# Layer 2 of a four-layer graph network reads a weighted incidence that layer 0 has stored, where it built one in each of its two convolutions

## The chip, the cores and the metric

One core of a Trainium2 chip runs the whole program. The metric is device microseconds of one execution. A core has TensorE (PE; its weight loads are shown apart as PEld), VectorE (DVE), ScalarE (ACT), GpSimd (POOL) and SyncE (SP), and 16 DMA engines.

## The reference, cut to what matters

6250 nodes with 64 features, 200,000 edges sorted by target `dst`, a weight per edge, and four layers in a row. What the change touches is layer 2's graph convolution, which runs twice, and layer 0, whose edge rounds now have a second product:

```python
# layer 0: gated messages over all edges
k = sigmoid(relu(concat(x[tgt], x[src]) @ cw1 + cb1) @ cw2 + cb2)
msg = k * sin(phases[src] - phases[tgt])
agg = segment_sum(msg, tgt)
# layer 2: gcn_conv, called twice with the same edges and weights
deg = segment_sum(ew, dst) + 1.0
dinv = rsqrt(deg)
norm = dinv[src] * ew * dinv[dst]
h = x @ W
agg = segment_sum(norm[:, None] * h[src], dst)
agg = agg + h * (1.0 / deg)[:, None]
# layer 3: two convolutions over the same edges, without edge weights
msg = (h_src @ W1 + h_src * h_dst @ W2) * norm[:, None]
agg = segment_sum(msg, dst)
```

## The kernel before, in words

Edges are cut into tiles of 128 (one edge a partition), four tiles (`J`) to a group, 392 groups (`NG`), four groups (`U`) to a turn. Since targets are sorted, a tile's targets lie in a narrow window of nodes. Node tables have 49 columns of 128 nodes (`NT`).

Edges reach the engines in two ways. In the first, GpSimd issues one indirect DMA per tile (line 572, four per group) that gathers the source rows, and TensorE multiplies the rows by a one-hot of the targets; VectorE adds the window into the sums (`E`). Layers 0 and 1 do this for all 392 groups. In the second, dense one, a tile has an incidence: a matrix from sources, written as 128 x 49, to the `win` targets of its window. It is a product of a one-hot of the source's low digit and a row that marks the high digit and target; the sum is then 49 products of the node table (128 nodes x 64) with the incidence, added up in PSUM, and an add of `win` columns per tile. Layer 3 does this for its dense part with a bf16 incidence without weights that layer 1's rounds build and store to HBM (`inc3`). It gathers the last 64 groups.

Layer 2 builds its incidence in each convolution (`sum_sources`). For each of 944 tiles, VectorE makes the 128 x 128 one-hot (L1714) and the marks times the edge weight (L1715, 147 to 343 columns), both f32; TensorE multiplies them (L1668); ScalarE copies the result out of PSUM (L1643); TensorE multiplies the table by it (L1687); VectorE adds the windows (L1729). 156 groups are gathered beside that (L1660, L1739, L1747). The round ends with a shift of the window columns (L1755 to L1573).

Layer 0's edge rounds (`layer0_edges`) are a loop of slots, one per group. Per group: VectorE makes the expander, a one-hot of 64 window nodes by 512 edges (L869); TensorE multiplies it by the window's gate terms, four f32 products (L843); VectorE adds the gathered gate terms, applies the relu and reduces (L896, L899, L903); ScalarE makes the gate (L825); VectorE makes a plain bf16 one-hot (L875) and the gated f32 one (L880, four instructions); TensorE multiplies the weights' parts by the plain one for the degrees (L851) and the gathered rows by the gated one (L854); VectorE adds both (L888, L890). A group passes through three slots, so each engine works on up to three groups in turn, in the order that the program writes. `Ring` semaphores let a buffer be one or two groups ahead. Layer 3 (`stored_sums`) has the same structure over batches: SP loads the stored incidence in two alternating buffers, TensorE multiplies (L2152, L2159) and gathers (L2175), VectorE adds one window after the other, each waiting for the one before (L2214), and reads the window bases eight at a time. A leftover pass (`leftover_sums`, from L2239 to L2285) follows it, at least once.

## Time and profile before

| | |
|---|---|
| median of 3 runs | 7622.08 us (7609.73 to 7639.22) |
| profiled execution, own time | 7613.77 us |
| its span | 7612.0 us |
| PE, PEld busy | 6107.2 us (80%), 4625.2 us (61%) |
| DVE busy | 4982.1 us (65%) |
| POOL busy | 4762.0 us (63%) |
| ACT busy | 1838.4 us (24%) |
| DMA | 743.63 MB, mean 98 GB/s |
| mean granted TensorE clock | 0.797 |

The span is a sequence of stages that share no work: layer 0's edge rounds from 171 to 2142 us, layer 1's from about 2290 to 4345, layer 2's two sums from 4424 to 5386 and 5489 to 6444, layer 3's two from 6578 to 7020 and 7104 to 7547, with node stages between. Busy shares of the whole span average over stages with different limits, so they are to be read by stage.

### The profile page before, as it was taken

What the parts mean: (1) busy time and instruction counts of PE and PEld (TensorE: products, weight loads), DVE (VectorE), ACT (ScalarE), POOL (GpSimd) and SP (SyncE); (2) the same over time, 40 slices, a digit from 0 to 9 for tenths busy, and PEclk for the clock granted to TensorE, in tenths of its full rate; (3) what the DMA queues carried; (4) which work ended last, traced back from release to release, by engine and by line L of the source; (5) the groups of instructions that cost most, each with busy time, mean ns of one, the idle gap of its engine ahead of it and who ended that gap; (6) DMA issues with size and microseconds to landing.
All of it is one profiled execution on the core that took longest, in us unless ns stands there. A gap on an engine that the chain in (4) does not pass through costs nothing. (4 is left out here: it accounts for less than half of the span.)

```text
span 7612.0 us, 169418 instructions
## 1 busy us (share of the span) xinstructions
PE 6107.2 (80%) x44804; PEld 4625.2 (61%) x44804; DVE 4982.1 (65%) x18456; ACT 1838.4 (24%) x5490; POOL 4762.0 (63%) x4919
## 2 busy tenths in 40 slices
PE   5888888888868888888888778887688887476676
PEld 3777777777745566556565556565366564365464
DVE  6666666666655666666665488887688886544444
ACT  2000000000013334445552233332233332100100
POOL 1777777777717777777777555676166673363462
PEclk9555555555558999999999889999799999688788
DMA  2444444344323444444453311111011111465574
GB/s 76 108 109 108 108 108 108 108 108 108 108 64 100 108 107 113 120 121 142 152 159 99 70 26 21 24 26 23 21 22 23 25 27 29 144 233 187 178 248 137
DMA packets 456485, 743.63 MB, mean 98 GB/s; under 512 B 226224, under 2 KB 260398, under 8 KB 451764
## 3 DMA queue, kind: packets, MB, share of 16 engines
q0 software_dynamic: 182016, 276.61, 16.5%
q1 hardware_dynamic: 262330, 370.90, 15.4%
q10 hardware_dynamic: 11808, 92.33, 3.0%
q8 instruction: 132, 2.16, 0.1%
q14 instruction: 199, 1.63, 0.1%
HBM read 624.33 MB, written 111.84 MB: 97 GB/s over the span
## 5 line engine op out<-in xcount | busy, mean ns | idle before, releaser
L572 POOL DMA_INDIRECT node_arrays<-tab,gather_ids x4376 | 4224.4, 965 | 1679.5 <-issue 1443.1
L1668 PE MATMUL bank<-node_arrays 128*128 128x147 f32 (+4 forms) x3776 | 1071.3, 401 | 211.3 <-DVE node_arrays L1715 191.4
L1668 PEld LDWEIGHTS bank<-node_arrays 128*128 128x128 f32 x3776 | 615.9, 199 | 574.4 <-DVE node_arrays L1715 398.4
L1643 ACT COPY node_arrays<-bank 128x147 f32<-128x147 f32 (+4 forms) x1888 | 639.5, 358 | 860.6 <-PE bank L1668 845.1
L843 PE MATMUL bank<-node_arrays 64*128 64x64 f32 x3136 | 771.1, 424 | 16.5 <-DVE node_arrays L869 16.3
L1715 DVE TENSOR_SCALAR node_arrays<-iota_free,near_tile_columns 128x147 f32<-128x147 f32 (+4 forms) x1888 | 779.2, 413 | 0.7
L854 PE MATMUL bank<-onehot,node_arrays 128*128 128x64 f32 x3136 | 772.4, 428 | 0.0
L1358 PEld LDWEIGHTS bank<-identity,node_arrays 128*80 128x80 f32 x3136 | 388.6, 161 | 577.5 <-DMA node_arrays<-tab,gather_ids 496.9
L843 PEld LDWEIGHTS bank<-node_arrays 64*128 64x128 f32 x3136 | 697.5, 325 | 62.8 <-DVE node_arrays L869 16.8
L572 POOL DMA_INDIRECT edge_weights<-tab,gather_ids x512 | 483.0, 943 | 374.9 <-issue 286.7
L854 PEld LDWEIGHTS bank<-onehot,node_arrays 128*128 128x128 f32 x3136 | 698.5, 328 | 26.2
L1383 DVE TENSOR_SCALAR node_arrays<-node_arrays,window_node_ids 64x512 f32<-64x512 int32 x392 | 203.7, 520 | 773.8 <-PE bank L1358 398.8
L1358 PE MATMUL bank<-identity,node_arrays 128*80 128x128 f32 x3136 | 462.7, 295 | 264.2 <-DMA node_arrays<-tab,gather_ids 262.9
L2152 PE MATMUL bank<-node_arrays 128*128 128x224 bf16 (+2 forms) x3332 | 394.3, 285 | 231.2 <-DVE node_arrays L2214 188.0
L2214 DVE TENSOR_TENSOR node_arrays<-node_arrays,bank 128x7 f32 (+2 forms) x1792 | 293.6, 164 | 427.4 <-DVE node_arrays L2214 129.0
L825 ACT ACTIVATE gates<-gate_inputs,w_cb 128x4 f32<-128x4 f32 x392 | 116.6, 297 | 1814.8 <-DVE gate_inputs L903 1814.8
L1714 DVE TENSOR_SCALAR node_arrays<-iota_free,near_tile_columns 128x128 f32<-128x128 f32 x1888 | 542.9, 288 | 14.3 <-PE bank L1668 3.0
L896 DVE TENSOR_TENSOR node_arrays<-bank,node_arrays 128x256 f32<-128x256 f32 x392 | 166.4, 425 | 551.4 <-issue 285.4
L2152 PEld LDWEIGHTS bank<-node_arrays 128*128 128x128 bf16 x3332 | 321.8, 109 | 296.2 <-DVE node_arrays L2214 146.1
L1729 DVE TENSOR_TENSOR node_arrays<-node_arrays,bank 128x3 f32 (+4 forms) x1888 | 272.4, 144 | 316.0 <-PE bank L1687 172.7
L1687 PE MATMUL bank<-node_arrays 128*64 128x96 f32 (+2 forms) x8624 | 464.6, 251 | 0.0
L1280 ACT CAST node_arrays<-bank 128x343 bf16<-128x343 f32 (+2 forms) x896 | 452.7, 540 | 23.4 <-PE bank L1321 20.7
(261 smaller groups left out, 9264.5 us busy)
## 6 DMA issues: line engine op xcount, KB each, us to landing
node_arrays<-in_dst_rows SPq DMA_DIRECT2D x784, 128.0 KB, 3.0
node_arrays<-tab,gather_ids POOLq DMA_INDIRECT x4376
node_arrays<-inc SPq DMA_DIRECT2D x28, 1400.0 KB
node_arrays<-inc SPq DMA_DIRECT2D x28, 1344.0 KB
node_arrays<-inc SPq DMA_DIRECT2D x16, 1800.0 KB
inc<-node_arrays ACTq DMA_DIRECT2D x16, 1764.0 KB
node_arrays<-inc SPq DMA_DIRECT2D x16, 1728.0 KB
node_arrays<-in_ea_T SPq DMA_DIRECT2D x392, 64.0 KB
```

The costliest lines, as they stand in the source:

```text
L572: nc.gpsimd.indirect_dma_start(rows[:, u * J + j, :], None, table, bass.IndirectOffsetOnAxis(ap=m.idx[:, u, j:j + 1], axis=0)).then_inc(ga ...
L843: last = nc.tensor.matmul(z[:, j * D:(j + 1) * D], ot[:, g.b, j * P:(j + 1) * P], win[:, g.b, :], start=True, stop=True)
L854: last = nc.tensor.matmul(m.ps[2 + g.b][:, 0:WIN], rows[:, g.u * J + j, 0:2 * D], m.onehot[:, g.b, j, :], start=(j == 0), stop=(j == J - 1))
L1280: kept.inc(nc.scalar.copy(unit(g, g.half, g.u * s.per_group + j), build_banks[j % 2][:, 0:s.width].rearrange("p (t c) -> p t c", c=s.win)))
L1358: last = nc.tensor.matmul(z[:, j * P:(j + 1) * P], rows[:, g.u * J + j, :], m.ident[:], start=False, stop=(j == J - 1))
L1643: kept.inc(nc.scalar.copy(buf.inc(d)[:, :, k * win:(k + 1) * win], inc_banks[d.mod(j, 4)][:, 0:width].rearrange("p (t c) -> p t c", c=win)))
L1668: made.inc(nc.tensor.matmul(inc_banks[new.mod(j, 4)][:, 0:width], buf.row1[:, b, :], buf.mark[:, b, 0:width], start=True, stop=True))
L1687: last = nc.tensor.matmul(m.ps[2 + old.half][half, 0:old.steps.cols], buf.table[:, t, :], buf.inc(old)[:, t, :], start=(t < 2), stop=(t >= ...
L1714: nc.vector.tensor_scalar(buf.row1[:, b, :], m.iota[:, 0:P], lo, None, ALU.is_equal)
L1715: marks.inc(nc.vector.tensor_scalar(buf.mark[:, b, 0:width], m.iota[:, 0:width], combo, weight, ALU.is_equal, ALU.mult))
L2152: last = nc.tensor.matmul(out, buf.table[:, t, 0:2 * D], inc[part][:, :, k, :], start=(t == 0), stop=(t == NT - 1), skip_group_check=True)
L2214: sums.inc(nc.vector.tensor_tensor(m.E[:, ds(bases[k % 8], win)], m.E[:, ds(bases[k % 8], win)], m.ps[2 + old.h][:, k * win:(k + 1) * win] ...
```

## The change

Layer 0's edge rounds now build, for the first 1176 tiles (three in every group's slot: slot g builds tiles 3g to 3g+2), an f32 incidence with the edge weights in it and store it (`inc2`). Each tile's product is three bf16 products: the one-hot of the low digit times one of three bf16 parts of the weight (L1036, one VectorE instruction per tile over 3 x 128), by bf16 marks (L1040, `win` x 49 = 147 to 392 columns). ScalarE copies it from PSUM (L952) and issues the store of six tiles (L956). The low digits and columns are made in layer 0's node stage (`WeightedColumns`), and the window's gate terms are there split into three bf16 parts, so that the gate product is twelve bf16 products (L992) for four f32 ones. ScalarE takes over the gated one-hot (L966).

Layer 2 (`weighted_sums`) loads the stored incidence in 70 batches of 24 or 12 tiles, with two buffers, and gathers the last 98 groups (156 before); TensorE has 49 products per batch (L1789). There is no shift at the end of a round; a leftover pass follows, as in layer 3. In layer 3's sums (`stored_sums`) VectorE reads 16 window bases at a time, starts a batch by reading them ahead of the wait for the product, adds the gathered groups first, and waits on a semaphore that counts within the batch.

```diff
+PER_GROUP = 3
+TURN_TILES = 2 * U * PER_GROUP
+UNIT_TILES = 2 * PER_GROUP
...
-    for turns, dense, win in ((6, 8, 3), (3, 6, 4), (3, 5, 5), (7, 4, 6), (3, 3, 7)):
+    for turns, win, per in ((14, 3, 2), (8, 4, 2), (6, 5, 2), (8, 6, 4), (4, 7, 4), (9, 8, 4)):
...
 def layer0_nodes(nc, m, w, ins, dr):
+                if rest := columns.part(nc, step, c):
+                    rest.then_inc(rest_set, 1)
...
+            columns.keep(nc, step).then_inc(columns_kept, 1)
+            for _, tiles in HALVES:
+                left = ab3[:, tiles, D:P]
+                for k in range(3):
+                    to = parts[:, tiles, k, :]
+                    step(nc.vector.tensor_copy(to, left))
+                    if k < 2:
+                        step(nc.vector.tensor_tensor(left, left, to, ALU.subtract))
...
 def layer0_edges(nc, m, w, ins, dr, rounds):
+                def keep_tiles(g):
...
+                        kept.inc(nc.scalar.copy(whole[:, :, k * s.win:(k + 1) * s.win],
+                                                build_banks[j][:, 0:s.width].rearrange("p (t c) -> p t c", c=s.win)))
+                    if g.u % 2:
+                        kept.done(act, tile(g, PER_GROUP - 1))
+                        act.dma_start(dr["inc2"][:, ds((g.turn - 2 * s.turn0) * (2 * s.unit) + (s.at0 + b * s.unit), s.unit)],
+                                      unit[:, b, 0:s.unit]).then_inc(stored[b], 16)
...
                         for j in range(J):
-                            last = nc.tensor.matmul(z[:, j * D:(j + 1) * D], ot[:, g.b, j * P:(j + 1) * P],
-                                                    win[:, g.b, :], start=True, stop=True)
+                            for k in range(3):
+                                last = nc.tensor.matmul(z[:, j * D:(j + 1) * D], ot[:, g.b, j * P:(j + 1) * P],
+                                                        win[:, g.b, k * D:(k + 1) * D], start=(k == 0), stop=(k == 2))
                         z_set.inc(last)
+                    if g := at(3):
+                        marked.done(pe, g.g)
+                        for j in range(PER_GROUP):
+                            kept.done(pe, tile(g, j), PER_GROUP)
+                            for k in range(3):
+                                last = nc.tensor.matmul(build_banks[j][:, 0:g.stretch.width], scaled[g.b][:, j, k, :],
+                                                        mark[:, g.b, j, 0:g.stretch.width], start=(k == 0), stop=(k == 2))
+                            made.inc(last)
...
+                    for j in range(PER_GROUP):
+                        nc.vector.scalar_tensor_tensor(
+                            out=scaled[g.b][:, j], in0=bc(ids.unsqueeze(1), [P, 3, P]), scalar=lo[:, j:j + 1],
+                            in1=bc(near_w[:, g.half, first + j, :].unsqueeze(2), [P, 3, P]), op0=ALU.is_equal, op1=ALU.mult)
+                    for j in range(PER_GROUP):
+                        last = nc.vector.tensor_scalar(mark[:, g.b, j, 0:s.width], m.iota16[:, 0:s.width],
+                                                       combo[:, j:j + 1], None, ALU.is_equal)
...
+def weighted_sums(nc, m, dr, name):
...
+                used.done(sp, n.b, 2)
+                sp.dma_start(incidence(n), dr["inc2"][:, ds(n.n * size + s.at0, size)]).then_inc(landed[n.h], 16)
...
-            sum_sources(nc, m, dr, rounds2, f"l2e{conv}")
+            weighted_sums(nc, m, dr, f"l2e{conv}")
+            leftover_sums(nc, m, dr, f"l2r{conv}", left_turns2, left_rounds2, WeightedBuffers(m).rows, m.ew)
             layer2_out(nc, m, w, dr, conv)
```

The order of VectorE in one slot of layer 0's loop, before (L875 is the plain one-hot, L880 the gated one, L888 and L890 the adds; `l0e_` is the stage, so `l0e_segments` counts finished groups of L854):

```order
L875 TENSOR_TENSOR node_arrays<-bank,near_columns 128x256 [waits l0e_segments,l0e_gate]
L880 TENSOR_SCALAR onehot<-bank,near_columns,gates 128x64 x4
L617 ISA
L617 TENSOR_LOAD window_base
L888 ISA [waits l0e_added,l0e_segments]
L888 TENSOR_TENSOR node_arrays<-node_arrays,bank 4x64
L890 ISA
L890 TENSOR_TENSOR node_arrays<-node_arrays,bank 128x64
```

and now (L1052 the plain one-hot, L1036 the weighted one-hots, L1040 the marks, L1061 and L1063 the adds):

```order
L1052 ISA [waits l0e_segments]
L1052 TENSOR_TENSOR node_arrays<-bank,target_in_window 128x256
L520 ISA
L1036 SCALAR_TENSOR_TENSOR node_arrays<-bank,near_tile_columns 128x384 [waits l0e_incidence_psum]
L1036 SCALAR_TENSOR_TENSOR node_arrays<-bank,near_tile_columns 128x384 x2
L1040 TENSOR_SCALAR node_arrays<-iota_free,near_tile_columns 128x245 x3
L623 REGISTER_ALU
L623 TENSOR_LOAD window_base
L1061 ISA [waits l0e_added,l0e_segments]
L1061 TENSOR_TENSOR node_arrays<-node_arrays,bank 4x64
L1063 ISA
L1063 TENSOR_TENSOR node_arrays<-node_arrays,bank 128x64
```

Four instructions of 64 columns have left the slot, and six, three of 384 elements and three of 245 columns, stand between the one-hot and the adds; they wait for the products of two groups before.

The order of TensorE in one slot of layer 0, before (L843 the gate products, L851 the degrees, L854 the gathered rows):

```order
L843 MATMUL bank<-node_arrays 128x64 [waits l0e_gate_sum,l0e_window_in0,l0e_expander]
L843 MATMUL bank<-node_arrays 128x64 x3
L851 MATMUL bank<-node_arrays 4x64 [waits gathered1,l0e_onehot]
L851 MATMUL bank<-node_arrays 4x64 x3
L854 MATMUL bank<-onehot,node_arrays 128x64 x4
```

and now (L992 the gate products, L1000 the incidences, L1007 the degrees, L1013 the rows):

```order
L992 MATMUL bank<-node_arrays 128x64 [waits l0e_gate_sum,l0e_window_in1,l0e_expander]
L992 MATMUL bank<-node_arrays 128x64 x11
L1000 MATMUL bank<-node_arrays 128x147 [waits l0e_incidence,l0e_marks]
L1000 MATMUL bank<-node_arrays 128x147 x2
L1000 MATMUL bank<-node_arrays 128x147 [waits l0e_incidence]
L1000 MATMUL bank<-node_arrays 128x147 x2
L1000 MATMUL bank<-node_arrays 128x147 [waits l0e_incidence]
L1000 MATMUL bank<-node_arrays 128x147 x2
L1007 MATMUL bank<-node_arrays 4x64 [waits l0e_added,l0e_plain_onehot]
L1007 MATMUL bank<-node_arrays 4x64 x3
L1013 MATMUL bank<-onehot,node_arrays 128x64 [waits gathered2,l0e_onehot]
L1013 MATMUL bank<-onehot,node_arrays 128x64 x3
```

Nine products of 147 to 392 columns, for the group that is one slot further on, have moved in between the gate products and the degrees, and the gathered rows now wait for ScalarE's one-hot.

The order of TensorE in layer 2, before (L1687 the table's products, L1668 the incidences, L1660 the gathered rows):

```order
L1668 MATMUL bank<-node_arrays 128x147 [waits l2e0_incidence,l2e0_marks]
L514 REGISTER_ALU
L1660 MATMUL bank<-onehot,node_arrays 64x64 [waits gathered3,l2e0_added,l2e0_onehot]
L1660 MATMUL bank<-onehot,node_arrays 64x64 x3
L514 REGISTER_ALU [waits l2e0_incidence]
L1687 MATMUL bank<-node_arrays 64x96 [waits l2e0_summed]
L1687 MATMUL bank<-node_arrays 64x96 x11
L514 REGISTER_ALU
L1668 MATMUL bank<-node_arrays 128x147 [waits l2e0_incidence,l2e0_marks]
```

and now (L1789 the table's products, L1796 the gathered rows; the semaphore names are numbers reused from earlier stages):

```order
L1789 MATMUL bank<-node_arrays 64x72 [waits setup_hT_stored]
L1789 MATMUL bank<-node_arrays 64x72 x48
L1796 MATMUL bank<-onehot,node_arrays 64x64 [waits gathered2,setup_ln_var,setup_h_turned]
L1796 MATMUL bank<-onehot,node_arrays 64x64 x3
L1796 MATMUL bank<-onehot,node_arrays 64x64 [waits gathered3,setup_ln_var,setup_h_turned]
L1796 MATMUL bank<-onehot,node_arrays 64x64 x3
```

The incidences have left TensorE's row; a batch's 49 products stand in one run, with the gathered groups behind.

## Rows read from the trace of the kernel before

**Rows 1.** Table of stretches (start:end, length, busy per engine, clock, DMA share, GB/s).
```profile
core 0: us, PE busy (x) PEld busy (x) DVE busy (x) ACT busy (x) POOL busy (x), PEclk, DMA share, GB/s
0.00:168.00 168.00, 87.68 (x248) 49.15 (x248) 119.02 (x179) 42.04 (x82) 12.20 (x10) 0.97 0.29 73
171.00:2142.00 1971.00, 1730.75 (x7840) 1519.04 (x7840) 1343.59 (x4410) 152.13 (x790) 1482.18 (x1568) 0.50 0.40 108
4424.00:5386.00 962.00, 816.84 (x7440) 576.30 (x7440) 769.51 (x3818) 336.45 (x1103) 596.69 (x620) 0.95 0.12 22
5489.00:6444.00 955.00, 809.81 (x7440) 572.29 (x7440) 768.99 (x3815) 336.43 (x1103) 593.27 (x620) 0.96 0.12 22
6578.00:7020.00 442.00, 313.90 (x3844) 272.37 (x3844) 184.82 (x1024) 12.84 (x68) 241.48 (x256) 0.88 0.67 229
6580.00:6600.00 20.00, 13.15 (x143) 11.68 (x145) 2.24 (x10) 0.58 (x3) 15.10 (x16) 0.78 1.03 380
```

**Rows 2.** Groups of instructions by form, 600 to 1600 us (layer 0's edge rounds).
```profile
L572 POOL DMA_INDIRECT node_arrays<-tab,gather_ids x801 | 757.0, 945 | 243.9 <-issue 242.4 <-PE bank L854 1.5
L843 PE MATMUL bank<-node_arrays 64*128 64x64 f32 x1603 | 394.3, 424 | 0.0
L854 PE MATMUL bank<-onehot,node_arrays 128*128 128x64 f32 x1600 | 394.1, 428 | 0.0
...
L880 DVE TENSOR_SCALAR onehot<-bank,near_columns,gates 128x64 f32<-128x64 f32 x800 | 217.6, 332 | 0.0
L851 PE MATMUL bank<-node_arrays 128*4 128x64 bf16 x800 | 127.5, 212 | 116.4 <-DVE node_arrays L890 59.1 <-DVE onehot L880 53.0
...
L896 DVE TENSOR_TENSOR node_arrays<-bank,node_arrays 128x256 f32<-128x256 f32 x200 | 84.9, 425 | 278.4 <-issue 143.4 <-DMA node_arrays<-tab,gather_ids 135.1
...
L607 DVE COPY near_columns<-target_in_window 128x16 f32 x50 | 13.0, 259 | 4.6
```

**Rows 3.** The same view, 2500 to 4100 us (layer 1's edge rounds).
```profile
L572 POOL DMA_INDIRECT node_arrays<-tab,gather_ids x1231 | 1225.1, 995 | 375.5 <-issue 329.2 <-PE bank L1358 24.4 <-ACT gather_ids L591 21.9
...
L1394 DVE TENSOR_TENSOR onehot_src<-bank,node_arrays 128x512 bf16<-128x512 f32 x308 | 207.3, 673 | 0.0
...
L1400 DVE TENSOR_SCALAR node_arrays<-iota_free,near_columns 128x343 bf16<-128x343 f16 x552 | 135.5, 305 | 0.0
...
L1400 DVE TENSOR_SCALAR node_arrays<-iota_free,near_columns 128x490 bf16<-128x490 f16 x352 | 103.0, 351 | 0.0
```

**Rows 4.** Instructions in order of time, end of layer 2's first sums.
```profile
5371.76 4.86 PE L1687 MATMUL bank<-node_arrays 128*64 128x84 f32 x124
5373.95 0.77 DVE L1729 TENSOR_TENSOR node_arrays<-node_arrays,bank 128x7 f32 x3 [5.99 <-PE bank L1687]
...
5385.76 0.48 DVE L1755 TENSOR_SCALAR target_in_window<-target_in_window 128x624 f32<-128x624 f32 x1
...
5395.28 0.65 DVE L1573 TENSOR_SCALAR node_arrays<-node_arrays 128x944 f32<-128x944 f32 x1
```

**Rows 5.** Instructions in order of time, layer 3's sums.
```profile
6806.58 2.29 DVE L2214 TENSOR_TENSOR node_arrays<-node_arrays,bank 128x7 f32 x8 [2.90 <-PE bank L2152]
```

**Rows 6.** Groups of instructions by form, 6578 to 7020 us (layer 3's first sums).
```profile
L2195 DVE TENSOR_TENSOR onehot<-bank,edge_weights 128x256 f32<-128x256 f32 x64 | 24.5, 420 | 21.5 <-PE bank L2175 15.7 <-issue 4.7
L2206 DVE TENSOR_TENSOR node_arrays<-node_arrays,bank 64x64 f32 x64 | 13.7, 213 | 22.5 <-issue 15.9 <-DVE node_arrays L2206 4.1 <-DVE node_arrays L2214 0.8
```

**Rows 7.** In order of time, two bursts of TensorE at a granted clock of 0.50.
```profile
2132.72 0.37 PE L851 MATMUL bank<-node_arrays 128*4 128x64 bf16 x4 [1.40 <-DVE onehot L880]
...
6584.45 4.62 PE L2152 MATMUL bank<-node_arrays 128*128 128x224 bf16 x25 [21.84 <-DMA node_arrays<-inc]
```

**Rows 8.** Groups by form, 2147 to 2205 us: VectorE with PSUM and a pointer operand.
```profile
L977 DVE SCALAR_TENSOR_TENSOR node_arrays<-bank,w_fb,node_arrays 64x512 f32<-64x512 f32 x11 | 8.3, 756 | 8.5 <-PE bank L1011 8.4
```

**Rows 9.** In order of time, the leftover pass that ends layer 3's first sums.
```profile
7018.01 2.32 DVE L2214 TENSOR_TENSOR node_arrays<-node_arrays,bank 128x10 f32 x8 [0.61 <-DVE node_arrays L2214]
...
7038.43 0.35 DVE L2285 TENSOR_SCALAR window_base<-window_base 1x392 int32<-1x392 int32 x1
```

**Rows 10.** Groups by form, 0 to 168 us (layer 0's node stage).
```profile
L637 DVE CAST node_arrays<-node_arrays 128x1568 bf16<-128x1568 f32 x3 | 10.2, 3384 | 0.1
```

More of the change, by code:

```diff
@@ L1175, in items @@
         return at
-    for first, last, known in TURN_RANGES:
+    for first, last, known in ranges:
         for u in range(per):
@@ new lines, with __init__, tile @@
+class WeightedBuffers:
+    def __init__(self, m):
+        self.inc, = m.carve(m.AD, [(P, 2, WEIGHTED_BATCH)])
+        n = NG - WEIGHTED_LATE
+        self.rows, self.late, self.late_base = m.carve(m.C, [(P, U * J, D), (P, n, J), (P, n)])
+        self.table = m.TAB
+class WeightedBatch:
+    def __init__(self, step, i, k):
+        self.step, self.i, self.k, self.h = step, i, k, k % 2
+        turns2 = i - step.turn0 // 2
+        self.n = turns2 * step.per + k
+        self.b = self.n + step.batch0
+        gathers = U // step.per
+        self.groups = [WeightedGroup(i, u) for u in range(k * gathers, (k + 1) * gathers)]
+    def tile(self, n):
+        return self.n * self.step.batch + (self.step.tile0 + n)
```

770 lines of the change are left out of this document (404 added, 366 removed).

## The prediction, made before the changed kernel ran

> **What bounds the kernel now.** I read the table of stretches first, because the stages share no work and each has its own limit. In layer 0's edge rounds [rows 1] TensorE is busy 1731 of 1971 us, VectorE 1344, GpSimd 1482, and the granted clock is 0.50, the lower of its two levels, throughout. The busiest engine is not the bound. The groups by form [rows 2] show 801 gathers in 1000 us, 1.25 us each, with only 1.5 us of waiting for another engine: four gathers make a pitch of 5.00 us per group, and 392 groups the 1960 us. VectorE's row L896 is idle 278.4 us before it per 200 groups, 1.39 us each, "issue" and gathered rows: that is its slack, so it needs 5.00 - 1.39 - 0.08 (other idle) = 3.53 us per group. TensorE needs 1.97 (L843), 1.97 (L854) and 0.64 (L851), 4.58 at the low clock.
>
> Layer 2's sums last 962 and 955 us [rows 1], with TensorE busy 85% and VectorE 80% at a clock of 0.95, DMA at 0.12 of its time. The stage is bound by building the incidences. Layer 3's sums (442 us) do what layer 2's will do: they load it, at 229 GB/s on the mean and 380 at the start [rows 1].
>
> **Layer 2.** Its incidence has 1176 tiles x win x 49 = 296,352 f32 columns (turns times win is 252, over 49 turns; 24 tiles a turn), 151.7 MB per convolution. The limits of a batch:
> - VectorE, 24 tiles: an add costs 0.257 us at best (three in 0.77 [rows 4]) and 0.287 (eight in 2.29 [rows 5]); I take 0.27, so 6.5. Two reads of bases, 0.61 each [rows 9], 1.2. Two gathered groups: two one-hot instructions of 0.42 (as L2195 [rows 6]) and a wait of some 0.2 each, 2.1, and two late adds of 0.21 + 0.35 [rows 6], 1.1. With 0.2 for the hand-over, 11.1. With 12 tiles and one group: 5.7.
> - GpSimd: 5.0 per group, so 10.0 and 5.0.
> - DMA: 380 GB/s less the 0.12 share that gathers took [rows 1] is 334. A batch of 72, 84, 96, 120 columns (x 49 x 512 B) is 1.81, 2.11, 2.41, 3.01 MB: 5.4, 6.3, 7.2, 9.0 us.
> - TensorE: 124 instructions (62 products of 84 columns) in 4.86 us [rows 4], so 49 products take 3.8, and 5.5 at 120; a gathered group adds under 1. Not the bound at the higher clock.
> So 28 batches of 24 at 11.1 (VectorE, 311 us), and the 42 of 12 at the load's time and about 0.6 of hand-over between two buffers that are never both free: 16 x 6.2 + 8 x 6.9 + 18 x 7.8 = 295. Add 6 us to the first batch's landing (layer 3 [rows 7] starts 6.5 us after its load is issued at 6578) and 6 at the end: 618 us. The shift at the end goes (5385.8 to 5395.9 [rows 4], 10 us), and a leftover pass comes (7020.3 to 7038.8 [rows 9], 19 us with the barrier). Per convolution 958.5 - 618 - 9 = 331.5; two, **-663 us**. Bounds of the 618: 560, if loads and adds overlap wholly at the best rates, to 720, if the loads run at layer 3's mean of 229 GB/s (662 us) and the first batches stay bound by VectorE. Lower clock on TensorE would make the product 7.7 us at 84 columns and is inside the 720.
>
> **Layer 0's edge rounds.** Per group:
> - VectorE loses L880, 1.09, and L607's share, 0.07 [rows 2]. It gains three one-hots of 3 x 128. The nearest rows without a pointer operand are 256 elements in 0.425 [rows 2] and 512 in 0.673 [rows 3], 0.55 for 384; the same shape of instruction with a pointer and 512 elements takes 0.756 [rows 8], 0.08 more. I take 0.60 (0.55 to 0.63): 1.80. Three marks in 16-bit: L1400 is busy 135.5/552 = 0.245 at 343 columns and 0.293 at 490 [rows 3], so 0.215 at the mean width of 252: 0.65 (0.54 at 147 columns, 0.78 at 392). Three near copies per four groups, 0.26 each [rows 2]: 0.20. In all 3.53 - 1.16 + 1.80 + 0.65 + 0.20 = 5.02.
> - GpSimd issues what it did. In layer 1, where 16-bit marks, a bf16 incidence and its stores run beside the gathers, 1231 gathers took 1600 us [rows 3]: 1.30 each, 5.20 per group, with means of 995 ns for 945.
> - TensorE: twelve small bf16 products for L843, nine of 252 columns, the rest as it was. At the lower clock 25 products of 224 columns took 4.62 us [rows 7], 0.825 ns a column with the loads hidden, so nine are 1.87; a 64-column product is 0.093 (four in 0.37 [rows 7]) to 0.159 (127.5/800 [rows 2]), say 0.126, twelve 1.51. Sum 1.51 + 1.87 + 1.97 + 0.64 = 5.99; about half, 3.0, at the higher clock.
> - ScalarE: 3 x 0.4 of copies, four one-hots of some 0.25, gate and ids 0.5: under 3.3, hidden.
> - DMA: 151.7 MB more over 2000 us is 76 GB/s, a fifth of 380, on a share of 0.40. Hidden.
> Which clock? In [rows 1] it is 0.50 with PE 88% busy in products of 64 columns, and after 4.6 us of back-to-back 128x128 bf16 products [rows 7] layer 3 runs on at 0.88. The builds are of that kind, and grow from 147 to 392 columns; I expect the higher clock most of the time from the second or third width on. With GpSimd at 5.20 and VectorE at 5.02, two orders that meet at every slot, and some groups at 5.5 to 6 from TensorE, I take 5.40, +0.40 x 392 = **+157 us**; 5.1 (+39) to 6.0 (+392).
>
> The Trainium skill speaks against the marks (SBUF — State Buffer, "SBUF: two separate sides"): a VectorE instruction in a two-port mode locks GpSimd out of a port that both share, and GpSimd then cannot write the descriptors of its DMAs. The longer gathers of [rows 3] beside 16-bit marks agree. This rule's own result is among the rivals.
>
> **The rest.** Layer 0's node stage, where VectorE is busy 119 of 168 us [rows 1]: about 20 instructions over 1176 to 1568 columns for digits and columns, 13 to 15 us; six copies to bf16 and four subtractions over 1536 or 1600 elements, at L637's 1.9 us undisturbed (the mean of 3.4 [rows 10] has one stretched) and 1.8, 18 us. **+33** (20 to 45). The last stores drain, **+5**. Layer 3: 112 reads of bases per convolution (896 windows by eight), 0.61 each [rows 9], become 34 at a batch's start, partly behind the wait for the product, and 22 within. VectorE's sum there was 896 x 0.287 + 68 + 64 x 0.98 = 388 of 442 us, so most of it counts until GpSimd's 64 groups x 5.0 = 320 bound: 30 each, **-60** (0 to -90).
>
> Sum: 157 + 33 + 5 - 60 - 663 = -528. From the profiled execution's own 7613.8 that is 7086. The median of the runs shown is 7622.1, 8 us higher, so I say **7095**.
>
> **Rivals.**
> 1. TensorE stays at the lower clock all through layer 0: pitch 5.99, +388 for +157, so 7325. For it: 0.50 with PE 88% busy. Against: the builds are full-array. Chance 0.14.
> 2. The loads bound layer 2 at layer 3's mean rate: 700 for 618, twice, +164: 7260. For it: 229 GB/s there. Against: VectorE bounded that stage, not the loads. Chance 0.12.
> 3. The port lock in full: each marks' 0.215 us delays a gather, 5.00 + 0.65 = 5.65, +255 for +157: 7193. For it the 995 ns; against, that layer 1 with four such marks of 0.25 lost 0.20, not 1.0. Chance 0.10. The rule named above is this one.
> 4. Slower than before: at the lower clock the loads of layer 0's bf16 products are not hidden. A load is then 0.159 - 64 x 0.000825 = 0.106; twelve at 0.159 and nine at 0.314 make 1.91 + 2.83 + 2.61 = 7.35, +921 for +157: 7860. It turns the change to a loss from a pitch of 5.00 + (528 + 157)/392 = 6.75. Against it: [rows 7]'s 25 products hid theirs. Chance 0.03.
> 5. The change doesn't do what it says: were a tile's targets wider than its window, a convolution would have 196 leftover passes of 19 us. The widths are set for this edge list, and one pass is what I expect. Chance 0.01, slower.
>
> The forecast, 7095, has 0.60; its own range is 6930 to 7230, from the low ends of all terms taken half way and the high ends likewise. With rivals 1 to 3 the range for 8 in 10 is 6930 to 7340. A measurement of this kernel tells about 0.5% (38 us) from no change; faster by more has 0.95, within it 0.01, slower 0.04.
>
> **What would show it.** Layer 0's stretch of some 2120 us, gathers at 1.35 us each, L1036 at 0.60 and L1040 at 0.2 us; a clock well above 0.50 there. Layer 2's sums of 618 us each, with some 11 us per batch at first and DMA above 250 GB/s later. Layer 3's near 410. It is wrong if layer 0's pitch is above 6, if layer 2's sums last over 720, or if their VectorE waits mostly for loads in the first 28 batches.

## The result, and the profile after

The changed kernel takes 7151.18 us (median of 4 runs, 7137.85 to 7167.4), the kernel before 7630.65 (4 runs): a ratio of 0.9375, 95% interval 0.9357 to 0.9393. The profiled execution took 7144.57 us, its span 7142.8. The forecast was 7095, range 6930 to 7340.

The page of the changed kernel: busy time of each engine with its share of the span and its instructions, then the costliest groups of GpSimd and VectorE.

```profile
PE 5323.4 (75%) x50340; PEld 4102.1 (57%) x50340; DVE 4449.4 (62%) x14708; ACT 1931.1 (27%) x6234; POOL 4382.2 (61%) x4479
...
L578 POOL DMA_INDIRECT node_arrays<-tab,gather_ids x3920 | 3828.2, 977 | 1689.5 <-issue 1444.7
...
L1833 DVE TENSOR_TENSOR node_arrays<-node_arrays,bank 128x3 f32 (+5 forms) x2352 | 377.2, 160 | 539.0 <-issue 103.0
```

The last line is layer 2's new row of adds: 377 us of work with 539 us of idle time ahead of it. The table of stretches (columns as in [rows 1]): layer 0's edge rounds, its early and its late part, layer 2's two sums, the first batches of the first sums and their rest, then layer 3's two sums.

```profile
194.00:2197.00 2003.00, 1704.97 (x12882) 1303.06 (x12882) 1767.95 (x5374) 869.07 (x3513) 1519.38 (x1562) 0.61 0.60 182
300.00:1000.00 700.00, 602.62 (x4553) 509.12 (x4553) 609.45 (x1898) 277.42 (x1242) 531.84 (x552) 0.50 0.55 157
1400.00:2150.00 750.00, 612.61 (x4794) 411.89 (x4792) 672.96 (x1994) 356.35 (x1306) 572.66 (x582) 0.76 0.66 209
4506.00:5196.00 690.00, 417.24 (x7644) 408.69 (x7644) 290.44 (x1466) 18.95 (x98) 374.07 (x392) 0.78 0.65 240
5300.00:5985.00 685.00, 402.53 (x7649) 392.54 (x7649) 293.10 (x1475) 20.49 (x107) 375.83 (x394) 0.80 0.66 243
4520.00:4870.00 350.00, 182.42 (x3047) 178.34 (x3046) 154.82 (x790) 10.44 (x54) 207.37 (x217) 0.74 0.54 194
4890.00:5190.00 300.00, 216.97 (x4283) 213.07 (x4281) 123.11 (x614) 7.54 (x39) 144.44 (x152) 0.82 0.79 297
6118.00:6540.00 422.00, 306.03 (x3746) 263.98 (x3746) 177.76 (x980) 12.85 (x68) 242.12 (x256) 0.88 0.70 240
6630.00:7078.00 448.00, 318.71 (x3844) 274.89 (x3844) 189.46 (x1027) 15.66 (x69) 242.16 (x256) 0.87 0.67 227
```

Against [rows 1] layer 0 has VectorE at 88% for 68%, and its DMA at 182 GB/s for 108; layer 2's sums need half of TensorE's time and two fifths of VectorE's. To split the difference without a choice of borders I take instructions that both kernels have (first and last of a line, from the trace):

| stretch | before | after | difference | forecast |
|---|---|---|---|---|
| start to layer 0's first gate sum (L903, now L1076) | 180.7 | 193.4 | +13 | +33 |
| to the last gate sum: the edge rounds | 1956.4 | 2003.5 | +47 | +157 |
| to layer 1's first gate one-hot (L1392, now L1565) | 164.8 | 179.6 | +15 | +5 |
| layer 1's rounds | 2020.9 | 2027.9 | +7 | 0 |
| to layer 3's first window add (L2214, now L2308): layer 2 | 2275.5 | 1735.0 | -541 | -663 |
| layer 3, to its last window add | 948.9 | 937.9 | -11 | -60 |
| to the end | 64.8 | 65.5 | +1 | 0 |
| sum | 7612.0 | 7142.8 | -469 | -528 |

So the result lies 56 us above the forecast as the sum of misses of both signs: layer 0 cost 110 us less than I gave it (and its node stage 20), layer 2 gave 122 less and layer 3 some 49 less. The experiments look for the reason of each. All their expectations are written against the changed kernel. Most of them were timed once, so their stages are compared and not their totals; the profiles in which a stage has the same code tell how far it moves by itself: layer 0's rounds 1992.9 to 2003.5 us (nine profiles), layer 2 from its first window add to its last 1454.8 to 1468.7 (five), layer 3 935.4 to 941.5 (eleven).

### The profile page after: what moved, and what is told of

It reads as the page before. It is cut to its first block and busy times, and to the rows that moved or that the text cites. A ratio compares the mean times of both kernels' runs of the same rounds, so it can differ in the third digit from the quotient of the medians.

```text
span 7142.8 us, 170601 instructions
## 1 busy us (share of the span) xinstructions
PE 5323.4 (75%) x50340; PEld 4102.1 (57%) x50340; DVE 4449.4 (62%) x14708; ACT 1931.1 (27%) x6234; POOL 4382.2 (61%) x4479
## 5 line engine op out<-in xcount | busy, mean ns | idle before, releaser
L578 POOL DMA_INDIRECT node_arrays<-tab,gather_ids x3920 | 3828.2, 977 | 1689.5 <-issue 1444.7
L1000 PE MATMUL bank<-node_arrays 128*128 128x147 bf16 (+5 forms) x3528 | 710.3, 377 | 255.5 <-ACT node_arrays L952 248.1
L1789 PE MATMUL bank<-node_arrays 128*64 128x72 f32 (+3 forms) x13720 | 698.9, 271 | 192.9 <-DMA node_arrays<-inc 161.0
L1789 PEld LDWEIGHTS bank<-node_arrays 128*64 128x64 f32 x13720 | 675.0, 164 | 202.0 <-DMA node_arrays<-inc 89.7
L1013 PE MATMUL bank<-onehot,node_arrays 128*128 128x64 f32 x3136 | 665.9, 382 | 43.1 <-ACT onehot L966 37.2
L1000 PEld LDWEIGHTS bank<-node_arrays 128*128 128x128 bf16 x3528 | 412.6, 133 | 435.9 <-ACT node_arrays L952 248.0
L1013 PEld LDWEIGHTS bank<-onehot,node_arrays 128*128 128x128 f32 x3136 | 599.1, 285 | 90.4 <-ACT onehot L966 54.4
L1036 DVE SCALAR_TENSOR_TENSOR node_arrays<-bank,near_tile_columns 128x384 bf16<-128x384 f32 x1176 | 648.4, 603 | 3.4
L2308 DVE TENSOR_TENSOR node_arrays<-node_arrays,bank 128x7 f32 (+2 forms) x1792 | 293.9, 164 | 326.8 <-issue 55.3
L2240 PEld LDWEIGHTS bank<-node_arrays 128*128 128x128 bf16 x3332 | 320.6, 109 | 282.5 <-DVE node_arrays L2308 132.3
L1517 PE MATMUL bank<-w_w_m,node_arrays 96*128 96x64 f32 x3136 | 459.5, 292 | 3.4 <-ACT node_arrays L1475 0.7
L1528 PE MATMUL bank<-node_arrays 96*80 96x512 f32 x784 | 429.8, 631 | 36.8 <-DMA node_arrays<-in_ea_T 34.4
L966 ACT ACTIVATE onehot<-node_arrays,gates 128x64 f32<-128x64 bf16 x1568 | 417.9, 344 | 119.7 <-ACT node_arrays L952 109.7
L1796 PE MATMUL bank<-onehot,node_arrays 128*64 128x64 f32 x1568 | 161.1, 274 | 356.9 <-issue 190.5
L1517 PEld LDWEIGHTS bank<-w_w_m,node_arrays 96*128 96x128 f32 x3136 | 404.2, 202 | 35.2 <-ACT node_arrays L1475 8.8
```

The source lines that it names most:

```text
L578: nc.gpsimd.indirect_dma_start(rows[:, u * J + j, :], None, table, bass.IndirectOffsetOnAxis(ap=m.idx[:, u, j:j + 1], axis=0)).then_inc(ga ...
L966: last = nc.scalar.activation(m.onehot[:, g.b, j, :], oh1[:, g.b, j, :], ACT.Copy, scale=m.kgate[:, g.b, j:j + 1])
L1000: last = nc.tensor.matmul(build_banks[j][:, 0:g.stretch.width], scaled[g.b][:, j, k, :], mark[:, g.b, j, 0:g.stretch.width], start=(k == 0 ...
L1013: last = nc.tensor.matmul(m.ps[2 + g.b][:, 0:WIN], rows[:, g.u * J + j, 0:2 * D], m.onehot[:, g.b, j, :], start=(j == 0), stop=(j == J - 1))
L1036: nc.vector.scalar_tensor_tensor(out=scaled[g.b][:, j], in0=bc(ids.unsqueeze(1), [P, 3, P]), scalar=lo[:, j:j + 1], in1=bc(near_w[:, g.hal ...
L1517: last = nc.tensor.matmul(m.ps[2 + g.b][:, j * D:(j + 1) * D], m1[:, g.b, j * P:(j + 1) * P], w["w_m2"][:], start=True, stop=True)
```

## Experiments

**Layer 0: what sets the pitch of 5.12 us.** GpSimd's gathers in the changed kernel, then without the marks, with every mark made twice, and with every store made twice. The first:

```diff
-                    for j in range(PER_GROUP):
-                        last = nc.vector.tensor_scalar(mark[:, g.b, j, 0:s.width], m.iota16[:, 0:s.width],
-                                                       combo[:, j:j + 1], None, ALU.is_equal)
```

> Leaves out: layer 0's marks (L1040); the marks' buffer holds zeros, so layer 2's stored incidence is all zero and the output is not the reference's. In the changed kernel layer 0's edge rounds last 2014 us, 5.14 per group, and a gather is busy 965 to 985 ns, against 945 in the kernel before. Port theory: the 16-bit marks lengthen the gathers; without them a gather returns to 945 to 950 ns, the pitch to 5.00 to 5.03 and the stretch to 1960 to 1975 us. Store theory: the incidence's stores lengthen them; the gathers stay at 965 to 985 ns and the stretch at 1995 to 2014 us. VectorE theory: its 4.53 us busy per group set the pitch; then too the stretch falls to about 1965, but a gather stays at 965 ns or more.

The second adds this ahead of the marks, into a dead buffer:

```diff
+                    for j in range(PER_GROUP):
+                        nc.vector.tensor_scalar(twice[:, g.b, j, 0:min(s.width, 256)], m.iota16[...], combo[:, j:j + 1],
+                                                None, ALU.is_equal)
```

> Every mark of layer 0 is made twice, once into a dead buffer (at most 256 columns wide there): three more 16-bit marks per group, some 0.80 us of VectorE. VectorE was busy 4.53 us per group, so with them 5.33. If VectorE has only the gaps that the trace shows before L1069 (0.5 us, which are slack), the pitch becomes 5.35 to 5.50 and the edge rounds 2100 to 2160 us, VectorE-bound. Port theory: a gather grows by as much again as it did, to 990 to 1025 ns. Store theory: a gather stays at 965 to 985 ns.

The third sends each unit also to a region that nothing reads:

```diff
+                        act.dma_start(dr["inc4"][:, ds(... the same place ...)], unit[:, b, 0:s.unit]).then_inc(stored[b], 16)
```

> Layer 0 stores every unit of its incidence a second time, into a region that nothing reads: 76 GB/s more beside the rounds. Gathers are busy 945 ns in the kernel before, 971 in the changed one, 954 without the marks and 1000 with the marks made twice. If the remaining 9 ns are the stores' doing, gathers become 980 and the edge rounds (2003 us from the first gate sum to the last) grow by 10 to 20 us. If a stored byte costs as much as a mark does, gathers become 995 and the rounds grow by 45 us. If stores cost nothing, 971 ns and 2000 to 2006 us.

A kernel that stored only one part in 49 of each unit, to test the stores from the other side, gave no time.

Groups by form on GpSimd, 300 to 1900 us. The changed kernel:

```profile
L578 POOL DMA_INDIRECT node_arrays<-tab,gather_ids x1255 | 1218.1, 971 | 382.6 <-issue 377.1 <-ACT gather_ids L597 4.6 <-PE bank L1013 0.9
```

Without the marks:

```profile
L578 POOL DMA_INDIRECT node_arrays<-tab,gather_ids x1273 | 1213.8, 954 | 387.7 <-issue 382.3 <-ACT gather_ids L597 4.0 <-PE bank L1016 1.5
```

The marks made twice:

```profile
L578 POOL DMA_INDIRECT node_arrays<-tab,gather_ids x1227 | 1227.2, 1000 | 373.9 <-issue 370.5 <-ACT gather_ids L597 1.8 <-PE bank L1014 1.5
```

The stores made twice:

```profile
L578 POOL DMA_INDIRECT node_arrays<-tab,gather_ids x1257 | 1216.3, 968 | 384.6 <-issue 382.2 <-ACT gather_ids L597 1.8 <-PE bank L1015 0.6
```

The x gives the pitch (1600 us by x/4): 5.10, 5.03, 5.22, 5.09 us per group, and the times from the first to the last gate sum follow it: 2003.5, 1974.2, 2050.3 and 1999.7 us. In all four the gap before a gather is 0.30 us of "issue" and next to nothing is waited for on another engine: GpSimd sets the pace, and a gather's length is what moves. Its mean goes 954, 971, 1000 ns with no marks, one set and two, and does not move with the stores, which raised the DMA traffic of this stretch from 177 to 246 GB/s. The store theory falls, and the VectorE theory with it. The marks cost 17 and 29 ns in the mean of a gather, 0.07 and 0.12 us per group for sets of marks that keep VectorE busy 0.67 and 0.63 us. With the marks doubled VectorE is busy 1546.9 of the 1600 us, yet the pitch is 5.22, not the 5.35 to 5.50 that a sum of its instructions had given.

The mean hides what happens. The same gathers with least/median/greatest ns, in the kernel before, without the marks, in the changed kernel and with the marks twice:

```profile
L572 POOL DMA_INDIRECT node_arrays<-tab,gather_ids x1281: 942/946/968, 300.3 to 1899.7; - x183
L578 POOL DMA_INDIRECT node_arrays<-tab,gather_ids x1273: 942/946/1212, 299.5 to 1899.8; - x182
L578 POOL DMA_INDIRECT node_arrays<-tab,gather_ids x1255: 945/949/1585, 300.2 to 1899.6; - x180
L578 POOL DMA_INDIRECT node_arrays<-tab,gather_ids x1227: 942/946/1911, 299.4 to 1899.3; - x176
```

The usual gather takes 946 to 949 ns in all four, and some take longer, by up to 0.96 us. Over 975 ns are none of the gathers in the kernel before, 84 without the marks, 230 in the changed kernel and 399 with the marks twice. Of these, all 84, all 230 and 396 ran at the same time as a mark or as the expander (L1048), VectorE's two kinds of instruction that read and write without PSUM and give bf16; in the changed kernel no gather that met neither of them, whatever else VectorE did, took over 972 ns. That also gives the 9 ns between 945 [rows 2] and 954 a source: the expander's output is bf16 now and was f32 before, and without the marks it is the expander alone that the 84 long gathers meet. In the kernel before, 321 gathers met the f32 expander and none was longer than 968 ns. No run changed the expander by itself. So the port theory stands as far as its pattern goes: but for 3 gathers of the run with the marks twice, only a meeting with such an instruction made a gather long.

The Trainium skill (SBUF — State Buffer, "SBUF: two separate sides") has the loser of the shared port blocked for the whole of the other's instruction. The trace agrees with a block of that size: the longest gather of the changed kernel lost 0.64 us beside three marks of 0.30 each. That 0.67 us of marks per group cost only 0.07 is not because a block is short: of the 749 gathers that met a mark or the expander, 519 took their usual time.

**Layer 2: where 13.33 us per batch go.** VectorE in order of time, one batch of 24 tiles (start, busy time, line, what it waited for in brackets). A row that is merged says how many instructions it holds.

```profile
4599.48 0.42 DVE L1813 TENSOR_TENSOR onehot<-bank,node_arrays 128x256 f32<-128x256 f32 x1 [0.99 <-PE bank L1796]
4600.05 0.42 DVE L1818 TENSOR_TENSOR onehot<-onehot,edge_weights 128x256 f32<-128x256 f32 x1
4600.39 0.42 DVE L1813 TENSOR_TENSOR onehot<-bank,node_arrays 128x256 f32<-128x256 f32 x1
4600.95 0.43 DVE L1818 TENSOR_TENSOR onehot<-onehot,edge_weights 128x256 f32<-128x256 f32 x1
4602.33 3.47 DVE L1833 TENSOR_TENSOR node_arrays<-node_arrays,bank 128x3 f32 x12 [0.95 <-issue]
4606.77 0.76 DVE L1833 TENSOR_TENSOR node_arrays<-node_arrays,bank 128x3 f32 x3 [0.97 <-DVE node_arrays L1833]
4607.79 2.56 DVE L1833 TENSOR_TENSOR node_arrays<-node_arrays,bank 128x3 f32 x9 [0.26 <-DVE node_arrays L1833]
4611.25 0.21 DVE L1840 TENSOR_TENSOR node_arrays<-node_arrays,bank 64x64 f32 x1 [0.90 <-DVE node_arrays L1833]
4611.68 0.21 DVE L1840 TENSOR_TENSOR node_arrays<-node_arrays,bank 64x64 f32 x1 [0.21 <-DVE node_arrays L1840]
4612.82 0.42 DVE L1813 TENSOR_TENSOR onehot<-bank,node_arrays 128x256 f32<-128x256 f32 x1 [0.92 <-PE bank L1796]
```

From the first row to the last, 13.34 us (the mean of the 28 batches is 13.3), nothing of it a wait for a load: about 7.0 of adds, 2.8 in three idle stretches of 0.90 to 0.97, 1.9 of one-hots, 0.6 of late adds, and 0.92 to 0.99 for TensorE's late product. Those three stretches hold the reads of bases into VectorE's registers, which are not counted as busy but have rows of their own: count, least/median/greatest ns. In the changed kernel, first batches of layer 2:

```profile
L623 DVEq TENSOR_LOAD <-tile_window_base x57: 846/851/873, 4520.9 to 4889.9; - x57
L623 DVEq TENSOR_LOAD <-window_base x28: 533/536/586, 4529.9 to 4887.9; - x28
```

Twelve bases take 0.85 us and two take 0.54. Layer 3's reads of eight, in the kernel before:

```profile
L617 DVEq TENSOR_LOAD <-tile_window_base x112: 592/598/617, 6597.5 to 7017.3; - x112
```

And of sixteen, in the changed one:

```profile
L623 DVEq TENSOR_LOAD <-tile_window_base x55: 1096/1102/1134, 6135.6 to 6544.0; - x55
```

A read has only some 0.10 us of fixed price that a longer one saves: 0.60, 0.85 and 1.10 for 8, 12 and 16. The first test of it takes six at a time, `window_bases(nc, v, m.tile_i, old.tile(k), 6)` at every sixth tile:

> Layer 2's window bases are read six at a time in place of twelve: two more reads in each of the 28 batches of 24 tiles, one more in each of the 42 of 12. Today a batch of 24 takes 13.33 us, one of 12 with windows of 6 takes 6.65, the sums 685. Theory of a fixed price, 0.75 us per read (idle of 0.95 less the usual gap between two adds) whatever its length: 14.8 and 7.4 us, sums about 740. Theory of a price per base (eight took 0.61): a read of six costs half of one of twelve, so 13.3 to 13.6 and 6.7, sums 685 to 695.

It came out far above both theories: 7348.0 us, and layer 2 from its first window add to its last 1669 us for 1457, 106 per convolution. 98 more reads there made it 1.08 us for each. A read of six took 0.82 or 1.41 us, in turn: at the twelfth bases 0.82, at the sixth 1.41. So the place of the start matters. The next kernel puts a gathered group's base behind those of its twelve tiles and reads 13 at once, and thereby starts at multiples of 13:

```diff
-                places = window_bases(nc, v, m.tile_i, old.tile(0), 12)
...
+                        places = window_bases(nc, v, m.tile_i, g.q * 13, 13)
```

> In layer 2 the base of a gathered group lies beside the bases of its twelve tiles, so that one read of 13 fetches both; the late add comes ahead of its twelve tiles. The traces have reads of 1, 2, 8, 12 and 16 bases at 0.32, 0.54, 0.60, 0.85 and 1.10 us, and reads of six, which often start off a multiple of eight or twelve, at 0.80 to 1.45. If a base costs 0.06 us wherever the read starts: 0.92 per read, layer 2 from its first window add to its last 1457 us becomes 1400 to 1425. If the place at which a read starts decides: up to 1.5 us per read, and 1457 becomes 1460 to 1520.

And the same with 16 places for each 13:

```diff
-                        places = window_bases(nc, v, m.tile_i, g.q * 13, 13)
+                        places = window_bases(nc, v, m.tile_i, g.q * 16, 13)
```

> The same as joined_bases, but each group of 13 bases starts at a multiple of sixteen, not of thirteen. There a read took 1.10 us where its start was a multiple of four bases and 2.95 elsewhere, and a read of six 0.82 and 1.41. If the start decides, all reads now take 1.10: 2.20 per batch of 24 for the 2.24 of three reads, 1.10 per batch of 12 for 1.17; with the order of the late adds as in late_first, layer 2 lasts 1420 to 1440 us from its first window add to its last (1457 in the changed kernel, 1633 in joined_bases), and the kernel 20 to 35 us less than the changed one. If 13 itself is a bad length: 1600 or more.

The reads in the first sums of layer 2, at a stride of 13:

```profile
L623 DVEq TENSOR_LOAD <-tile_window_base x98: 1094/2948/2997, 4515.0 to 5262.8; - x98
```

At a stride of 16:

```profile
L623 DVEq TENSOR_LOAD <-tile_window_base x100: 1087/1094/1157, 4516.1 to 5298.8; - x100
```

Layer 2 took 1633 us with stride 13 (7315.46 in all), beyond both expectations, and 1431 with stride 16 (7118.11), as expected. The start decides: of the 98 reads at a stride of 13, the 25 whose start is a multiple of four took 1.09 to 1.12 us and the other 73 took 2.94 to 3.00. From a multiple of four, each whole four of bases costs about 0.25 us and each single one 0.22; from elsewhere every base is a single, 13 x 0.227 = 2.95. Two of two (0.54) and the sixes (a four and two singles 0.82, six singles 1.41) fit it. With the start right, a joint read costs what the two reads did (1.10 for 0.85 + 0.32 or half of 0.54), and what is left of the gain is that of the order of the late adds, tried by itself below. The Trainium skill (Runtime: NRT & Kernel Launch, "Instruction fetch mechanics") puts a register loaded from HBM at some 200 ns each even in bulk; these reads come from SBUF; the singles come near it at 0.227, and reads by aligned fours, at 0.06 a base, do not.

**Layer 3's sums as they were.** The old code of the sums, all else as in the changed kernel:

> The changed kernel with layer 3's sums as they were before: bases read eight at a time, and every add on the old ring. The forecast gave the new form 30 us per convolution. In the traces a read of sixteen bases takes 1.10 us and one of eight 0.60, so 56 pairs save only 5 to 6 us per convolution: from layer 3's first window add to its last 938 us become 945 to 955. By the forecast's reason they would become 998.

From the first window add to the last 947.6 us for 937.9 (935.4 to 941.5 with the new code). The new form is worth some 5 us per convolution, as 56 reads of 1.10 for 112 of 0.60 say, not 30.

**Layer 2: three edits.** First the order, late adds ahead of the window adds:

```diff
+                bases = window_bases(nc, v, m.base_i, old.groups[0].q + WEIGHTED_LATE, len(old.groups))
+                for g, base in zip(old.groups, bases): ... late add ...
                 places = window_bases(nc, v, m.tile_i, old.tile(0), 12)
                 ... window adds ...
-                bases = window_bases(nc, v, m.base_i, old.groups[0].q + WEIGHTED_LATE, len(old.groups))
-                for g, base in zip(old.groups, bases): ... late add ...
```

> Layer 2's sums add the gathered groups' rows ahead of the windows of their batch, not behind them. In the changed kernel a batch of 24 tiles takes 13.33 us: adds 7.0, two reads of twelve bases at 0.85, one of two at 0.54, one-hots 2.0, late adds 0.6, and 0.95 in which VectorE waits for TensorE's late products (L1796), which themselves wait for the late adds. Theory of that ring: the 0.95 goes, 12.4 per batch, the sums 685 to 655 us, the kernel 50 to 60 us shorter (0.7 to 0.8%). Rival: the 0.95 hides the read of bases or is only moved (VectorE then waits for the late product ahead of the window adds): no change, within 10 us.

Then the scaling of the gathered one-hots on ScalarE:

```diff
 # ScalarE
+                        for j in range(J):
+                            last = nc.scalar.activation(m.onehot[:, g.b, j, :], m.onehot[:, g.b, j, :], ACT.Copy,
+                                                        scale=m.ew[:, ds(g.tile_at(j), 1)])
+                        oh.inc(last)
 # VectorE
-                        oh.inc(nc.vector.tensor_tensor(m.onehot[:, g.b], m.onehot[:, g.b],
-                                                       bc(m.ew[:, g.tiles()].unsqueeze(2), [P, J, WIN]), ALU.mult))
```

> In layer 2's sums ScalarE, idle there, scales the gathered groups' one-hots (four instructions of about 0.34 us each), and VectorE only makes them plain. VectorE loses 98 instructions of 0.43 us and the gap behind each, 0.57 in all: 1.14 per batch of 24 tiles, 0.57 in the batches of 12 that VectorE bounds. Theory that VectorE alone bounds the 28 first batches: 13.33 to 12.2, sums 685 to 645, the kernel 65 to 85 us shorter. Rival, GpSimd and the loads bound behind it: less than 30 us.

Then the loads, in two pieces with places of their own:

```diff
-                used.done(sp, n.b, 2)
-                sp.dma_start(incidence(n), dr["inc2"][:, ds(n.n * size + s.at0, size)]).then_inc(landed[n.h], 16)
+                for part, at in enumerate(pieces):
+                    used.done(sp, 2 * n.b + part, 4)
+                    sp.dma_start(incidence(n, part), source[:, :, at, :]).then_inc(landed[n.h][part], 16)
```

> Layer 2's loads of the incidence come in two pieces with a semaphore each, as in layer 3, so that a piece's place is loaded again while the other is multiplied. Now the last 18 batches (96 columns, 2.35 MB) take 8.5 us each at 277 GB/s. Theory that the hand-over of a whole buffer costs there: 340 GB/s, 6.9 to 7.5 us each, 18 to 28 us per convolution, 35 to 55 in all. Rival, the loads already run at what the transfers give: no change, within 15 us. Nothing changes in the first 28 batches by either.

And all of them:

> The three edits of layer 2's sums together: late adds ahead, ScalarE scales the one-hots, loads in two pieces. If their gains add up: a batch of 24 tiles at 11.2 us, the last 18 at 7.2, the sums 685 to 590 us, the kernel 170 to 200 us shorter than the changed kernel, near 6965. If GpSimd (5.0 us per gathered group, so 10.0 per batch) or the loads take over early: 100 to 140 us shorter.

| kernel | median us | ratio to before | layer 2, first to last window add |
|---|---|---|---|
| changed kernel | 7151.2 | 0.9375 [0.9357, 0.9393] | 1456.6 |
| late adds ahead | 7125.5 | 0.9358 [0.9329, 0.9386] | 1433.3 |
| ScalarE scales | 7099.7 | 0.9316 [0.9291, 0.9341] | 1419.5 |
| loads in two pieces | 7100.0 | 0.9318 [0.9295, 0.9340] | 1413.5 |
| all three | 6981.4 | 0.9159 [0.9135, 0.9182] | 1301.4 |

The interval of "late adds ahead" overlaps that of the changed kernel, so its 26 us are not clear of noise. The stage, with 23 us, gave half of what was expected: the wait for the late product, 0.92 to 0.99 us ahead of the one-hots, is gone, but the idle stretch ahead of the window adds grew from 0.95 to 1.30 us, probably because the reads of bases that had stood apart now stand in a row. With ScalarE scaling the stage gained 37 us for an expected 65 to 85: the wait for the late product, 1.00 us at its first one-hot, stayed, and a second of some 0.4 came before the other. The pieces gave 43, as expected. Together they give 155 us in the stage, more than their sum of 103, and 170 in all, the low end of what was expected. VectorE in order of time, a batch of 24 in this kernel:

```profile
4592.36 0.76 DVE L1833 TENSOR_TENSOR onehot<-bank,node_arrays 128x256 f32<-128x256 f32 x2 [0.37 <-DVE node_arrays L1858]
4593.60 0.21 DVE L1845 TENSOR_TENSOR node_arrays<-node_arrays,bank 64x64 f32 x1 [0.48 <-issue]
...
4595.54 3.46 DVE L1858 TENSOR_TENSOR node_arrays<-node_arrays,bank 128x3 f32 x12 [1.30 <-PE bank L1809]
...
4604.41 0.75 DVE L1833 TENSOR_TENSOR onehot<-bank,node_arrays 128x256 f32<-128x256 f32 x2 [0.86 <-DVE node_arrays L1858]
```

The table of stretches for most of its batches of 12 tiles:

```profile
4900.00:5110.00 210.00, 152.76 (x3392) 145.81 (x3392) 85.55 (x465) 36.85 (x160) 109.40 (x116) 0.97 0.95 348
```

This batch of 24 takes 12.05 us; the mean of the 56 is 11.8 (expected 11.2), for 13.3 in the changed kernel, 12.8 with late adds ahead and 12.7 with ScalarE scaling. The last batches of 12 now run at a DMA share of 0.95 and 348 GB/s, for 0.79 and 297 in the changed kernel: the loads bound them. In the changed kernel's first sums the two buffers had come to be loaded at the same time and used one behind the other. TensorE there, in order of time:

```profile
5079.95 7.05 PE L1789 MATMUL bank<-node_arrays 128*64 128x96 f32 x98 [5.10 <-DMA node_arrays<-inc]
...
5087.31 4.29 PE L1789 MATMUL bank<-node_arrays 128*64 128x96 f32 x97
...
5096.90 7.11 PE L1789 MATMUL bank<-node_arrays 128*64 128x96 f32 x98 [4.84 <-DMA node_arrays<-inc]
```

Two batches of 2.41 MB in 17.0 us, 284 GB/s, with a wait of 5 us in every second one and a first product at the slower rate behind it. (The 2.35 MB and 277 GB/s of the expectation take the profile's 2352 KB for units of 1000 bytes.) These last 18 batches took 8.4 us each in the first sums and 7.3 in the second, with the same code; in pieces they took 6.7 in both.

Where the surplus comes from, the starts of the one-hots tell, both convolutions together. The batches of 24 took 743 us in the changed kernel, 719 with late adds ahead, 714 with ScalarE scaling, 748 in pieces and 660 with all three; the batches of 12 took 592, 590, 581, 551 and 528. So of the 52 us by which the three are worth more than their sum, some 35 lie in the batches of 24, which the loads did not bound. There the two edits of VectorE's own ring need each other: with ScalarE scaling alone VectorE waits twice for the late product, and with the late adds ahead alone it still makes and scales the one-hots. That is an argument from these rows; no run has those two edits without the third.

## Why the prediction was right, and where it was not

The forecast of a much faster kernel held, and 7151 lies within both its ranges. That it lies only 56 us off is partly luck: layer 0 and its node stage missed by 130 us one way, layers 2 and 3 by 171 the other. Its steps:

- **Layer 2 pays for everything: right. Its size, 618 us per convolution: too small.** From the issue of the first load to the last add it took 692 and 672. The failing term is VectorE's batch of 24 tiles, 11.1 us for a measured 13.3; 28 of them make 62 us. By parts: adds 6.9 for 6.5 (0.289 each, where I took 0.27 between two rows); the three idle stretches that hold the reads of bases 2.8 for 1.2, because I counted two and there are three, and gave twelve bases the price of eight; one-hots with the wait for the late product 2.8 for 2.1; late adds 0.6 for 1.1; and no hand-over for 0.2. The ring behind that wait (late adds, late product, next one-hots) could be read from the code, and I gave it 0.2 a group. The 42 smaller batches took some 303 us for 295, the mean of the two convolutions.
- **"It is wrong if VectorE waits mostly for loads in the first 28 batches": it did not.** DMA ran at 194 GB/s there. Rival 2, with its 700 us, came close to the stage's length by another road: no load bounded the first 28 batches, and in the others they ran at 297 GB/s, not 229.
- **Layer 0's pitch, 5.40: too high, 5.12.** GpSimd alone set it, at gathers of 0.971 + 0.30 us. Two terms were too large. VectorE's 5.02 was a sum of durations of single instructions on top of a need of 3.53 in which overlaps are counted once. In the changed kernel, 600 to 1600 us, the groups' busy times sum to 5.05 us per group, nearly my figure, but VectorE is busy only 884.6 of 1000 us, 4.49 per group: neighbouring instructions overlap, as the three one-hots do, 0.603 long and started 0.525 apart. And TensorE's 5.99 at the low clock: at a granted clock of 0.50 (300 to 1000 us) it is busy 602.6 of 700 us, 4.4 per group, at widths of 147 and 196 columns, for which my sum gives 5.2 and 5.6. My twelve small products at 1.51 take 0.8.
- **The costs of single instructions: right for the one-hot,** 0.603 us for 0.60; the marks took 0.26 to 0.32 for 0.215, as the groups by form at 147 to 392 columns show. ScalarE was never late.
- **The clock: right in kind, and worth less than I thought.** I expected the higher clock from the second or third width on. The profile has 0.50 up to about 1100 us, into the third width, and 0.76 on the mean after 1400. At the low clock the pitch was 5.1 at the widths up to 245 columns, so rival 4 falls, and rival 1 with its 388 us. That the clock did not matter at all is not shown: at 0.50 TensorE was busy 4.54 us per group at 196 columns (261.1 of 290 us from 800 to 1090), 0.28 more than at 147. At that rate, or at the 0.36 that my 0.825 ns a column gives for each further 49, it would need an estimated 5.7 to 6.0 at 392, more than GpSimd's 5.1; no run has the wide windows at the low clock.
- **Rival 3, the port: the mechanism is there, its price a ninth.** 0.07 us per group for 0.65. The rival had every mark delay a gather by its whole length; in the trace 230 of 1255 gathers are delayed at all, and some of these by the bf16 expander, which neither the forecast nor the rival had.
- **Layer 3, -60: the term failed,** -11. I took 0.61 as the price of a read, and it was that of eight bases.
- **The rest.** The node stage took +13 for +33. The stretch behind the edge rounds grew by 15 for 5, but the same code took 170.6 to 181.8 us there in the other runs of the changed kernel's kind, a growth of 6 to 17, so its size is not resolved.

## What to carry to other kernels

Add up an engine's time in a stage from its busy time in the table of stretches and not from means of single instructions: neighbours overlap, and the sum came out 0.5 us in 5 too high. Look at the least, median and greatest duration before a longer mean is taken for a small cost of every instruction: here most gathers were as before and some met a bf16 instruction of VectorE. Read the rows of register loads, which no busy share contains, before pricing a batch by its arithmetic, count every one of them in the code, and let tables that are read into registers start at multiples of four. Where small work items pass in a ring between two engines once per batch, edits that look worth little one by one should be tried together: 26, 51 and 51 us became 170.

## What the runs showed of the hardware

Three things. A read of many words from SBUF into VectorE's registers costs about 0.10 us, and 0.25 for each four words where it starts at a multiple of four; the words left over, and all words of a read that starts elsewhere, cost 0.22 each: 1.09 or 2.95 us for the same 13 words. A gather issued by GpSimd takes 946 to 949 ns beside most of VectorE's work and up to 1585 (1911 with the marks made twice) beside the 16-bit marks or the bf16 expander.

And the clock that a profile shows for a stretch is not always the one that TensorE had. Layer 0's rounds (columns as in [rows 1], then TensorE's groups by form from 300 to 1100 us) in the changed kernel:

```profile
300.00:1100.00 800.00, 692.61 (x5199) 583.66 (x5199) 696.48 (x2166) 318.67 (x1421) 607.76 (x631) 0.50 0.55 159
1250.00:2150.00 900.00, 746.62 (x5768) 512.90 (x5767) 807.21 (x2401) 423.12 (x1571) 686.91 (x700) 0.74 0.65 206
L1013 PE MATMUL bank<-onehot,node_arrays 128*128 128x64 f32 x1258 | 309.9, 428 | 22.7 <-ACT onehot L966 18.3 <-issue 3.3
```

With the late adds ahead, a kernel that differs only in layer 2:

```profile
300.00:1100.00 800.00, 693.02 (x5200) 584.29 (x5201) 699.49 (x2170) 318.28 (x1418) 607.96 (x631) 1.00 0.55 159
1250.00:2150.00 900.00, 750.76 (x5802) 514.48 (x5801) 812.38 (x2417) 426.52 (x1584) 685.94 (x703) 0.74 0.65 207
L1013 PE MATMUL bank<-onehot,node_arrays 128*128 128x64 f32 x1264 | 311.2, 428 | 22.4 <-ACT onehot L966 19.6 <-issue 2.2
```

At 0.50 and at 1.00 the same product takes 428 ns and TensorE is busy the same 693 us, while from 1850 us on, at a shown clock of 0.79, it takes 311. So TensorE ran at the lower clock in both. Eight of the twelve profiles with this code or nearly so show 1.00 there and four 0.50, and all twelve have the 428 ns; the traces of the eight hold no record of the clock before 1114 to 1375 us. The mean clocks of these profiles (0.775 to 0.788 and 0.846 to 0.864) are therefore not to be compared.
